# Nine weight slots copied early in place of five, six of them begun inside the weight preparation

### Which function is being tuned?

```python
# per sequence of 2048 tokens, width 1024; the attention part
q, k, v = silu(causal_conv4(h @ W_q)), ..., silu(causal_conv4(h @ W_v))
delta_out = delta_rule_chunkwise(q, k, v, sigmoid(h @ W_b))
fir_s, fir_l = causal_conv3(v), causal_conv31(v)
gate_in = concat([h, fir_s, fir_l, delta_out])            # 4096 wide
hid = gelu(gate_in @ W_fuse1 + b_fuse1)                   # "f1": 4096 x 2048
logits = hid @ W_fuse2 + b_fuse2
o = mix of fir_s, fir_l, delta_out, v by gates made of logits
x = x + rmsnorm(o) @ W_o
# feed-forward: weights rounded to -1, 0, 1 times the mean of their absolute values
wq = clip(round(w * scale), -1, 1) / scale                # scale = 1 / mean(|w|)
x = x + bitlinear(silu(bitlinear(y, w_gate)) * bitlinear(y, w_up), w_down)
```

### What was edited?

The list EARLY grows from five slots to nine. Three of their copies are put into GpSimd's preparation, after the seventh slot of w_g has landed; three more behind it, after the seventh slot of w_u has landed; the last three stay where all five were, at the first loads of f1. The number of copies in all (16 of f1, 2 of o) stays, and those left are made later, in the feed-forward of the first tile, as before.

```diff
-    EARLY = (4, 7, 10, 13, 15)
+    EARLY = (2, 4, 6, 8, 9, 11, 12, 14, 15)
+    BUBBLE = 3
@@ pool_pre
         pool_ln(e, w, 0)
         for i, (kind, n) in enumerate(DG):
+            if i == 2:
+                w.wait_ge(*s["wq_in"].at(0, WORD[6]))
+                for j in range(BUBBLE):
+                    pool_cast(e, w, j)
             w.wait_ge(*s["cdg"].at(i))
...
         for i in (len(DG) - 2, len(DG) - 1):
             w.wait_ge(*s["dg_out"].at(i))
+        w.wait_ge(*s["wq_in"].at(1, WORD[6]))
+        for j in range(BUBBLE, 2 * BUBBLE):
+            pool_cast(e, w, j)
@@ run_pool
-        done, late = 0, 0
+        done, late = 2 * BUBBLE, 0
...
             if (it, key, u) == (0, "f1", 1):
-                for _ in range(len(EARLY)):
+                for _ in range(len(EARLY) - 2 * BUBBLE):
                     pool_cast(e, w, done)
                     done += 1
```

### What does the profiler show before the change?

How to read it: one execution, slowest core, us unless ns; L and a number is a source line. 1 busy time by engine, 2 the same in 40 slices (tenths; PEclk the granted TensorE clock), 3 DMA queues, 4 the chain that set the end, 5 groups by cost and what they waited for, 6 DMA issues and landing times.

```text
span 3914.9 us, 63037 instructions; the slowest of 8 cores (3898.2 to 3914.9 us)
## 1 busy us (share of the span) xinstructions
PE 3408.6 (87%) x20958; PEld 1720.1 (44%) x21175; DVE 1788.7 (46%) x3780; ACT 1623.6 (41%) x2872; POOL 372.0 (10%) x559
## 2 busy tenths in 40 slices
PE   1056788999989998999989998999989998999799
PEld 0024434544445444544445444544445444544344
DVE  5525416661265406661366406661366406661343
ACT  3535437551464316541464316551464316451222
POOL 0100002000110002000110002000110002000100
PEclk7577799999999999999999999999999999999899
DMA  7898695865541565245531564135531564145214
GB/s 237 237 232 165 180 272 125 163 137 179 164 108 50 141 209 126 64 93 188 161 104 49 139 209 129 63 92 188 160 105 50 141 210 127 63 92 182 82 65 108
DMA packets 306016, 546.99 MB, mean 140 GB/s; under 512 B 224489, under 2 KB 224651, under 8 KB 273642
## 3 DMA queue, kind: packets, MB, share of 16 engines
q0 software_dynamic: 62384, 343.25, 30.6%
q1 hardware_dynamic: 242170, 182.92, 17.8%
q10 hardware_dynamic: 1152, 16.78, 1.5%
HBM read 490.26 MB, written 57.93 MB: 140 GB/s over the span
## 4 chain that ended last, share of the span: by engine, by line
PE 62%; DVE 10%; ACT 7%; DMA 6%; DVEq 6%; issue 6%; ACTq 3%; SPq 0%; POOL 0%; POOLq 0%
PE psD L1377 22%; PE psD L1618 13%; PE psD L1806 5%; PE psD L848 4%; PE psX L1822 3%; PE psY L1822 3%; DVE z L1691 2%; PE psD L877 2%; DMA dqb<-w_d 1%; PE psD L1523 1%; DMA wsl<-w_g 1%; DMA wsl<-w_u 1%; PE psD L1032 1%; ACT junk L1491 1%; DVEq L1280 1%
## 5 line engine op out<-in xcount | busy, mean ns | idle before, releaser
L1618 PE MATMUL psD<-ringq,yqf 128*128 128x512 fp8e4 x3984 | 969.2, 379 | 34.4 <-ACT tslc L1669 20.2
L1618 PEld LDWEIGHTS psD<-ringq,yqf 128*128 128x128 bf16 x3984 | 371.2, 98 | 379.3 <-issue 64.0
L1377 PE MATMUL psD<-ff,ring 128*128 128x512 bf16 x2008 | 462.2, 380 | 2.1
L848 PE MATMUL psD<-h,ring 128*128 128x512 bf16 x1480 | 351.1, 384 | 38.0 <-DMA ring<-w_v 22.8
L1389 ACT ACTIVATE hid<-psD,b1b 128x512 bf16<-128x512 f32 x128 | 87.8, 686 | 666.6 <-PE psD L1377 666.5
L1377 PEld LDWEIGHTS psD<-ff,ring 128*128 128x128 bf16 x2048 | 200.9, 98 | 243.4 <-issue 3.2
L1691 DVE SCALAR_TENSOR_TENSOR z<-psD,ystat,tslc 128x512 bf16<-128x512 f32 x256 | 191.9, 749 | 158.5 <-PE psD L1618 92.1
L1669 ACT ACTIVATE tslc<-psD,ystat 128x512 bf16<-128x512 f32 x256 | 175.6, 686 | 187.8 <-PE psD L1618 154.3
L1377 PE MATMUL psD<-h,ring 128*128 128x512 bf16 x976 | 242.8, 385 | 3.5 <-DVE do_feat L264 1.0
L1377 PE MATMUL psD<-do_feat,ring 128*128 128x512 bf16 x1024 | 241.9, 379 | 0.0
L848 PEld LDWEIGHTS psD<-h,ring 128*128 128x128 bf16 x1536 | 142.0, 99 | 224.8 <-issue 76.8
(11 more groups left out here) (324 smaller groups left out, 5194.3 us busy)
## 6 DMA issues: line engine op xcount, KB each, us to landing
ring<-s_wf POOLq DMA_DIRECT2D x117, 1024.0 KB, 6.6
x<-x SPq DMA_DIRECT2D x16, 2048.0 KB, 12.7
ringq<-s_wg POOLq DMA_DIRECT2D x64, 512.0 KB, 3.6
ringq<-s_wu POOLq DMA_DIRECT2D x64, 512.0 KB, 3.6
ringq<-s_wd POOLq DMA_DIRECT2D x64, 512.0 KB, 4.3
wsl<-w_g SPq DMA_DIRECT2D x8, 2048.0 KB, 32.0
wsl<-w_u ACTq DMA_DIRECT2D x8, 2048.0 KB, 32.1
dsb<-w_d SPq DMA_DIRECT2D x16, 1024.0 KB, 21.5
```

Source lines behind the costliest of these rows:

```text
L848: i = e.matmul(ps[b][:, :], sl[:, k * 512 + (m % 4) * 128:k * 512 + (m % 4) * 128 + 128], h[:, k * 512:(k + 1) * 512], start=(k == 0), sto ...
L1377: i = e.matmul(ps[b][:, :], chunk(sl, k), part(k), start=(k == 0), stop=(k == 31))
L1618: i = e.matmul(ps[b][:, :], yqf[it % 2][:, k * 512 + t2 * 128:k * 512 + t2 * 128 + 128], sl[:, k * 512:(k + 1) * 512], start=(k == 0), sto ...
```

### How fast was the old version?

| what | value |
|---|---|
| median of 3 runs | 3918.69 us (3914.64 to 3919.35) |
| the profiled execution | 3916.47 us, span 3914.9 us (core 2, the slowest of 8: 3898.2 to 3914.9) |
| TensorE busy over the span | 3408.6 us, 87% |
| last slot of w_g there; last slot of w_u there (timeline, chain) | 74.0 us; 166.2 us |
| first projection matmul (chain) | 211.8 us |
| first f1 stage on TensorE (chain) | 452.5 to 588.3 us |
| refill distance of the ring in it, undisturbed (timeline: 514.31, 521.42, 528.54) | 7.1 us a slot |
| longest piece of the chain in it | the transfer dqb<-w_d, 42.44 us from 517.21 |
| the eight loads of w_u, 2048 KB each: own queue's packets (page, queue q10) | 1.5% of 16 engines' span |

### Faster or slower?

New time over old: 1.0036, so close to no change.

The median is 3937.29 us of 9 runs, against 3918.69 us of 9 runs before. The ratio is 1.0036 with a 95% interval of 1.0023 to 1.0049: slower by about 14 us.

What follows compares the result with a forecast made beforehand. DMA engines were taken to bound the weight preparation until 210 us, TensorE mostly the first f1 stage. Group costs of +6 and +4 us and a gain of -9 us sum to +1 us: 3919 us, no change, range 3908 to 3931 us.

Steps and rivals of the forecast that it cites:

- What bounds the kernel there: Weight preparation until 210 us: DMA engines set the pace, TensorE stands still, the chain runs through loads of w_g and w_u.
- The price of a copy: Weight preparation: priced from a 7.3 us load of w_u; three copies about 20 us of transfer at best, 30 at worst.
- The gaps: Idle DMA time taking most copying: 13 us before the first load of w_u, 19 us idle in the second stretch.
- The cost of the first group: Behind the seventh slot of w_g: last slot 4 to 5 us later, some 2 us into w_u loads; about +6 us.
- The cost of the second group: Behind the seventh slot of w_u: last slot delayed some 3 us, idle time holds the rest; about +4 us.
- Where the copies begin: First group starts at 68.4 us, beside the last slot of w_g; sharing between two queues delays that slot 4 to 5 us.
- The gain in f1: First f1 stage: four slots converted instead of seven; TensorE regains the longest wait, 8.0 us, and a little more; -9 us.
- The copies taken out of the stretch after 317 us were waited for by nobody.: Stretch after 317 us, ahead of f1: nothing waited for the copies removed there, so no term in the sum.
- The slower way out: Copies at 10 us each: 10 us more go into the loads, half the gain lost, 3932 us; chance of slower 0.27.

### Why was the prediction wrong?

The forecast was no change, 3919 us in a range of 3908 to 3931; measured were 3937.29 us and a ratio of 1.0036 (1.0023 to 1.0049), slower. The main cause: each group of three copies, 2 MB read and 1 MB written for each, occupies the DMA engines for 28.4 us (core 2), and the idle stretches in the weight preparation, behind the loads of w_g and behind those of w_u, had 18.3 and 17.4 us free. What doesn't fit holds up the loads of w_g and w_u, and TensorE, idle until then, begins its first projection 21.6 us later (231.0 for 209.4, mean of the cores). With one, two and three copies in each gap, begun behind the last slot, the delay against none was -0.7, 4.5 and 18.0 us, on two chips; counted from each run's own last slot of w_g it was 0.4, 4.6 and 19.5 us.

- **What bounds the kernel there.** Right. The chain ran through the loads of w_g and w_u, and the delay reached the end with little change: 21.6 us lost up to the first projection, 7.6 won in f1, the rest within 2 us.
- **The price of a copy.** This is the step that failed, the term of the sum that was mis-sized. The forecast took the time that a 2 MB load of w_u occupied the engines, 7.3 us, and so 20 us for three copies (three times 7.3 is 22 already); it named 30 us only as the worst case. Measured were 28.4 us. The lower price holds for a copy that runs alone: 7.2 us, measured with one copy in each gap. Two at once occupy 9.5 us each (19.0 us for two, 28.4 for three), and the kernel keeps two in flight. The spacing of about 10 us between copies before the change said so and was read only as an upper bound.
- **The gaps.** The first was mis-sized the other way. The forecast took 13 us, from the last slot of w_g to the issue of the first load of w_u; by the queues' shares 18.3 us were free from 68 to 104 us. That hid part of the error in the price. For the second gap it took 19 us, near the 17.4 measured.
- **The cost of the first group.** Forecast +6 us: 4 to 5 from sharing with the last slot of w_g and 2 for what runs over. In the changed kernel the last slot of w_g came 6.3 us late on average (10.6 on core 2) and the seventh slot of w_u, ahead of the second group, 11.8 us late, so the overrun was not 2 but 5 to 6 us. 28.4 less 18.3 makes 10 us. With the first group alone in the preparation the first projection came 14.0 us late; what the few us above 10 consist of was not traced.
- **The cost of the second group.** Forecast +4 us, 3 of them at the last slot of w_u. The last two slots of w_u came 17.3 us apart for 6.7 (mean of the cores), 10.6 us more, of which 9.8 were left at the first projection; 28.4 less 17.4 makes 11. The difference of 21.6 and the 14.0 of the first group alone gives 7.6, from runs that need not be of one chip.
- **Where the copies begin.** The forecast blamed the sharing with the last slot for most of the cost. Begun behind the last slot, the same copies left w_g at 74.1 us and lost 18.0 us all the same up to the first projection, and some 9 more from there to f1 (247.1 us for 238.4): they went into the loads of w_u and of the first projection weights. The later start changed which transfer was late and saved nothing. The Trainium skill, "DMA: Bandwidth & Descriptors", section "Queues, rings and completion order", says that an engine takes turns between its queues packet by packet. The trace agrees in so far as two queues shared the engines and the tail of w_g needed 15.4 us for 5.6; whether the length of the copies' packets made it so was not shown.
- **The gain in f1.** Forecast -9 us, measured -7.6 (132.0 to 124.4), and 124.6 with all nine copies at the loads of f1. The size was nearly right, the wait was not, so the close number is luck: the forecast gave the longest wait, 8.0 us, to the late w_down transfer. It is still 8.0 us long after the change. It is the one that hangs on GpSimd's order, for which the forecast said five. The late transfer stood ahead of the wait of 5.7 us. This one and a third of 1.5 us, 7.3 us in all, are gone.
- **"The copies taken out of the stretch after 317 us were waited for by nobody."** Right for the ones taken out: with three left there in place of five, the stretch from the first projection to f1 took 238.4 us for 237.6. More than five was another matter. With nine there, the loads of w_down came late, VectorE and then the delta rule waited, and the stretch from the first projection to f1 took 261.8 us for 238. That ate the whole gain (ratio 1.0014, 0.9974 to 1.0053).
- **The slower way out.** The forecast named 3932 us, by copies of 10 us each and half of the gain lost, and 3932 to 3933 us is what the ratio gives. The price of 10 us is what happened, but that the number fits is luck: the gain held, and the 10 us more that this way added were too few. By the forecast's own gaps of 13 and 19 us, six copies at 10 us are 28 us too many, where it counted 20, the 10 of its sum and 10 more. With the measured 9.5 us and the gaps read by the queues' shares, the sum would have been +21 and -9, 3931 us.

### What carries over to other kernels?

An idle gap in the transfer engines is a budget in their time: take its free share by the queues' shares, take the price of the transfer from one of the same kind with as many in flight, and put in only what fits. Work that does not fit is no cheaper for beginning a little later: it goes into the next saturated run of loads. A stretch where nobody waits for the transfers now may hold a few more and not all: look at how far off the next one that is waited for lies.

### What did the runs show of the hardware?

A copy from HBM to HBM with conversion of 4 bytes to 2 occupied the 16 engines for 7.2 us alone (6.9 to 8.3 over the cores in the first gap) and for 9.5 us with a second one in flight (8.3 to 9.6), on the same 1.05 MB written. Alone it landed 9.0 to 11.4 us after its issue; of two issued together the later one landed after 18.7 to 23.5 us, about twice the time of one. And the order of the dimensions in a copy's addresses can outweigh the rest: with 4 as the outermost dimension two copies took 53.9% of the engines' time (76 to 90 us), and the first one took 50 us instead of 15.
